# Last dense pass: the first norm's sums of squares by one wide Square on ScalarE and a reduce on VectorE

### What does this kernel compute?

```python
def _layernorm(x, axis=-1, eps=1e-05):
    m = jnp.mean(x, axis=axis, keepdims=True)
    v = jnp.var(x, axis=axis, keepdims=True)
    return (x - m) / jnp.sqrt(v + eps)

# layer 2
h = features @ W_neigh.T + b_neigh
...
s = (h + seg_sum) / jnp.maximum(cnt, 1.0)
z = jnp.concatenate([features, s], axis=-1) @ W_lin.T + b_lin
# layer 3
node_h = jax.ops.segment_prod(msg, dst, num_segments=N)
return _ssp(node_h @ W3 + b3)
...
x = _layernorm(x + _L2_gnn_ref(x, edge_index, ...), axis=-1)
x = _layernorm(x + _L3_gnn_ref(x, edge_attr_128, edge_weight, src, dst, ...), axis=-1)
```

### What does the change do?

The first norm's squares come from one Square over the group's 128x512 in PSUM, without an accumulator. VectorE adds them up by tile with a `tensor_reduce`, first of the wide operations in its step. The buffer of these squares gets two halves that alternate, and the second norm's squares a buffer of their own. The first deviation, the scaling, the add, the second norm and the store each come one step later.

```diff
-    squares = sb("squares", [128, 2, NT, 128])
+    squares, squares2 = sb("squares", [128, 2, NT, 128]), sb("squares2", [128, NT, 128])
...
-        return [(0, load), (6, store)], finish
+        return [(0, load), (7, store)], finish
...
-        def measure(g, k, r, size):
+        def square(g, k, r, size):
             p, t = size
-            s = k % 4
             act.wait_ge(sum_made, g + 1)
-            if reused(g, 1):
-                act.wait_ge(power_made, g)
-            for j in range(t):
-                last = act.activation(squares[0:p, 0, j, :], summed[s][0:p, j * 128:(j + 1) * 128], ACT.Square,
-                                      accum_out=power[0:p, s, j:j + 1])
-            last.then_inc(power_made, 1)
+            if reused(g):
+                act.wait_ge(power_made, g - 1)
+            act.activation(flat(squares[0:p, k % 2, 0:t, :]), summed[k % 4][0:p, 0:t * 128], ACT.Square) \
+                .then_inc(squared, 1)
...
-                last = act.activation(squares[0:p, 1, j, :], u2[0:p, s, j, :], ACT.Square,
+                last = act.activation(squares2[0:p, j, :], u2[0:p, s, j, :], ACT.Square,
...
-        return [(2, measure), (0, copy), (2, deviation), (4, measure2), (4, deviation2)], None
+        return [(2, square), (0, copy), (3, deviation), (5, measure2), (5, deviation2)], None
...
+        def reduce(g, k, r, size):
+            p, t = size
+            dve.wait_ge(squared, g + 1)
+            if reused(g, 4):
+                dve.wait_ge(dev_made, g - 3)
+            dve.tensor_reduce(power[0:p, k % 4, 0:t], squares[0:p, k % 2, 0:t, :], AX.X, ALU.add).then_inc(power_made, 1)
...
-        return [(3, invert), (5, invert2), (3, scale), (5, scale2), (3, add)], None
+        return [(4, invert), (6, invert2), (2, reduce), (4, scale), (6, scale2), (4, add)], None
```

More of the change, by code:

```diff
@@ L1061, in last_dense_stage @@
     x_in, stored = ([sem(f"{name}{k}") for k in range(LOADS)] for name in ("x_in", "stored"))
-    (row_made, x_turned, x_t_out, sum_made, power_made, dev_made, inv_made, y_made, u2_made, power2_made, dev2_made,
+    (row_made, x_turned, x_t_out, sum_made, squared, power_made, dev_made, inv_made, y_made, u2_made, power2_made, dev2_made,
      inv2_made, y2_made) = (sem(k) for k in (
-         "row_made", "x_turned", "x_t_out", "sum_made", "power_made", "dev_made", "inv_made", "y_made", "u2_made",
+         "row_made", "x_turned", "x_t_out", "sum_made", "squared", "power_made", "dev_made", "inv_made", "y_made", "u2_made",
          "power2_made", "dev2_made", "inv2_made", "y2_made"))
```

### Where does the old version spend its time?

The page is one execution under the profiler, slowest core; times in us unless marked ns, Lnnn a source line. Parts: engine busy times, 40 slices in busy tenths (PEclk is TensorE's granted clock), DMA queues, the critical chain, the costliest instruction groups (busy, mean ns, idle before and its releaser), DMA issues. The chain is left out here.

```text
span 2848.9 us, 37516 instructions
## 1 busy us (share of the span) xinstructions
PE 1480.2 (52%) x8318; PEld 1151.2 (40%) x8318; DVE 1803.9 (63%) x6426; ACT 1406.4 (49%) x4520; POOL 1368.4 (48%) x1281
## 2 busy tenths in 40 slices
PE   0188888855663666537772145554567665121211
PEld 0077777755562322236661135443333333111111
DVE  6665556646672999978885548888365556243444
ACT  0088888841112566649993259999222222111111
POOL 0044444447776888500005700000777775677776
PEclk9999999987886778769995569998786787555555
DMA  0167767755551111126663247776111111222211
GB/s 19 65 174 216 218 212 216 213 159 152 148 147 50 44 41 41 28 70 211 213 205 104 84 174 240 244 244 227 47 57 57 57 57 56 76 65 61 64 56 39
DMA packets 253793, 345.66 MB, mean 121 GB/s; under 512 B 34641, under 2 KB 163123, under 8 KB 253440
## 3 DMA queue, kind: packets, MB, share of 16 engines
q1 hardware_dynamic: 208224, 245.23, 26.6%
q0 software_dynamic: 45472, 99.40, 12.5%
HBM read 181.26 MB, written 166.88 MB: 122 GB/s over the span
## 5 line engine op out<-in xcount | busy, mean ns | idle before, releaser
L997 ACT ACTIVATE d_y<-d_u,d_shift,d_norm_inv 128x128 f32<-128x128 f32 (+1 forms) x782 | 319.8, 480 | 0.3
L1981 POOL DMA_INDIRECT e_xa<-x,by_start_own_at x98 | 109.2, 1114 | 381.1 <-SPq L1968 351.5
L707 POOL DMA_INDIRECT p_xs<-x,p_other_i x98 | 98.8, 1009 | 362.4 <-issue 224.2
L1855 POOL DMA_INDIRECT x<-e_y,by_end_store_at x98 | 96.3, 983 | 361.1 <-DVE e_y L614 335.2
L2248 PE MATMUL e_turned<-ident,e_message 128*128 128x128 f32 x98 | 26.9, 428 | 333.6 <-DVE e_product L2318 288.5
L952 PE MATMUL d_turned<-ident,d_x 128*128 128x128 f32 (+1 forms) x782 | 125.9, 285 | 119.0 <-DMA d_x<-x 118.3
L2274 ACT ACTIVATE e_size<-e_out_ps 128x512 f32<-128x512 f32 (+1 forms) x25 | 14.7, 588 | 328.0 <-PE e_out_ps L2260 328.0
L590 DVE BATCH_NORM_STATS2 d_norm_stats<-d_u 128x6 f32<-128x128 f32 (+1 forms) x782 | 170.7, 281 | 6.7
L1016 DVE SCALAR_TENSOR_TENSOR d_u<-d_summed,d_x 128x512 f32<-128x512 f32 x196 | 134.6, 687 | 55.6 <-ACT d_y L997 47.1
L614 DVE TENSOR_SCALAR e_y<-e_u,e_norm_moments,e_norm_inv 128x128 f32<-128x128 f32 x294 | 82.9, 358 | 121.9 <-ACT e_norm_inv L607 78.1
L2248 PEld LDWEIGHTS e_turned<-ident,e_message 128*128 128x128 f32 x98 | 17.4, 216 | 340.1 <-issue 246.9
(11 more groups left out here) (438 smaller groups left out, 5873.7 us busy)
## 6 DMA issues: line engine op xcount, KB each, us to landing
d_x<-x SPq DMA_DIRECT2D x291, 256.0 KB, 3.1
x<-d_y SPq DMA_DIRECT2D x194, 256.0 KB, 2.1
last<-d_both SPq DMA_DIRECT2D x97, 512.0 KB, 2.9
rows_d<-p_row SPq DMA_DIRECT2D x24, 776.0 KB, 5.2
p_dist_row<-weight_flat SPq DMA_DIRECT2D x24, 256.0 KB, 4.7
p_ea<-edge_attr SPq DMA_DIRECT2D x24, 256.0 KB, 3.6
factors<-e_rows SPq DMA_DIRECT2D x24, 256.0 KB, 2.5
x_ends<-e_y SPq DMA_DIRECT2D x24, 256.0 KB, 3.2
```

Of the source, the lines that this page charges most:

```text
L707: pool.indirect_dma_start(out=xs[:, k, j, :], out_offset=None, in_=t["x"], in_offset=bass.IndirectOffsetOnAxis(ap=other_i[:, g * GT + j:g ...
L997: last = act.activation(y[0:p, s, j, 0:128], u[0:p, s, j, :], ACT.Identity, scale=norm["inv"][0:p, s, j:j + 1], bias=shift[0:p, s, j:j + 1])
L1981: pool.indirect_dma_start(out=to[:, k, j, :], out_offset=None, in_=t["x2"], in_offset=bass.IndirectOffsetOnAxis(ap=numbers[:, g * GT + j:g ...
```

### What were the times without the change?

| what | value |
|---|---|
| median of 3 runs | 2843.57 us (2840.68 to 2847.3) |
| the profiled execution, its own time | 2850.73 us |
| its span in the profile | 2848.9 us |
| VectorE (DVE) busy in the span | 1803.9 us |
| ScalarE (ACT) busy in the span | 1406.4 us |
| copies of the last dense pass (L1121), first and last start | 1665.4 and 1976.3 us |

### Did it help?

Change in run time: +0.49%.

| | before | after |
|---|---|---|
| median of 6 runs | 2845.56 us (2840.68 to 2847.3) | 2858.22 us (2854.49 to 2863.37) |
| ratio to before, 95% interval | | 1.0049 (1.0034 to 1.0063) |
| the profiled execution's span | 2848.9 us | 2861.5 us |
| first to last copy of the pass | 311.0 us | 318.8 us |
| last copy to the last store's issue | 12.4 us | 16.8 us |

The changed kernel is 12.7 us slower. The profiled executions differ by 12.6 us, and the pass holds nearly all of it: 7.8 us between its first and last copy, and 4.4 us of longer drain behind that.

A forecast was written before the change was run, and what follows sets the result against it. The prediction took VectorE to become the bound in the last dense pass, 0.11 to 0.19 us a group above 3.21; over 98 groups 11 to 19 us, plus some 2 us drain: 2843.6 + 14 = 2857.5 us, range 2848 to 2868.

The forecast's parts named there:

- ScalarE is relieved: Last dense pass: swapping four Squares with accumulator reads for one wide Square takes ScalarE from 3.21 to about 2.7 us a group.
- VectorE becomes the bound: Last dense pass: a reduce of 0.60 to 0.68 us exceeds VectorE's idle 0.49 us, giving 3.32 to 3.40 us a group.
- A loop of load, transposes, copy, second Squares, Square, reduce and scalings: Last dense pass: a load waits behind a store needing the second scaling; 10.0 us per three groups, expected not to rule.
- The sum: Over 98 groups 11 to 19 us, plus some 2 us of drain; 14 us added to 2843.6 us.
- The drain: End of the last dense pass: the extra step of lag adds some 2 us.
- The way to the other side: One-operand reduce takes about 0.35 us, fits VectorE's idle time; group about 3.1 us, kernel near 2833 us; faster by over 0.2%: 0.08.

### Why the time was right and the bound was wrong

The forecast of 2857.5 us met the measured 2858.22 us, but for a wrong reason, and so by luck. The main cause of the measured 12.7 us is a loop through SyncE's queue: each load is issued behind a store that waits for VectorE's second scaling, and from that load to a later second scaling runs a chain that now holds the wide Square and the reduce. With one number changed in that queue's order (the store one step further back, so that loads go out one group earlier) the changed kernel took 2837.97 us, 0.2% less than the kernel before, while the same edit on the kernel before left it at 2841.4 us, no measurable difference.

- **ScalarE is relieved: right.** The forecast gave it 2.7 us a group after the change; when nothing held it up but a full VectorE it was busy 35.02 of 40 us, 2.74 us of a group of 3.13.
- **VectorE becomes the bound with 3.32 to 3.40 us a group: wrong, and the step that failed.** Its own need is 3.13 us, which it showed once the loads came earlier: it was busy 40.00 of 40 us, and a group took 3.13 us. That is less than the 3.22 us of the kernel before; VectorE's own work with the reduce does not cost the 12.7 us.
- **Why that term was too large.** It added the reduce to VectorE's busy time of 2.72 us a group before. That busy time was taken from an engine that waits once a group, and around a wait it counts ends of instructions that the next one would otherwise overlap: the two reciprocals of a group show 0.17 and 0.18 us there, but with VectorE never idle the next instruction starts 0.08 and 0.06 us after theirs. By such starts its old work takes 2.56 us and the reduce 0.57 us to the next start: 3.13 us. The forecast had 2.72 and 0.60 to 0.68.
- **A loop of load, transposes, copy, second Squares, Square, reduce and scalings at 3.34 us a group, which "should not rule": right in size, and it rules.** Measured were 3.33 us a group (and 10.0 us for three groups, the forecast's own figure, are 3.33 us each). The loop was priced correctly and then set aside without a reason: its price lay inside the 3.32 to 3.40 us that stood beside it as VectorE's work, a range about 0.2 us too high. That the two fell together is why the sum came out.
- **The sum.** The forecast's terms, 11 to 19 us for the groups and 2 us of drain, make 13 to 21 us; it took 14, at the low end, and gave no reason. Measured were 12.7 us: a group took 0.11 us more in the middle of the pass, but the pass from its first to its last copy only 7.8 us more, since its first 16 groups took no longer than before, and the drain 4.4 us more.
- **The test between the two.** With the reduce cut to 32 of 128 squares per row, 0.40 us a group came off VectorE's work, but the group fell only 0.10 us, to 3.23, and VectorE stood at 35.60 of 40 us: the kernel took 2842.77 us. With the loads two steps ahead as well it took 2798.82 us, against 2835.92 us with those loads and the whole reduce: there the 0.40 us came through in full, from 3.13 us a group to 2.73.
- **Where the loop comes from.** Before, the first sums of squares were needed on VectorE one step after ScalarE made them, and only as a finished deviation. The change lets VectorE's reduce wait for the Square of the same step, with its own scalings behind it, and the Square stands on ScalarE behind the copy that waits for the load. This is read from the engines' lists and the timeline; a reduce one step later, which would test it, was not tried. The later steps alone, with the old arithmetic, took 2844.8 us, the same as before.
- **The drain: said 2 us, was 4.4 us** from the last copy to the last store's issue (12.4 to 16.8 us). With the later steps alone it was 15.0 us, so the extra step accounts for 2.6 us of it.
- **The way to the other side that the forecast named, a reduce of 0.35 us, did not come:** the reduce took 0.65 to 0.68 us. The way that was really open was to give the loads a lead, and it makes the change worth about 0.2% instead of costing 0.5%.

That the wait sits ahead of the issue is what the trace shows: in the changed kernel the second scaling ended at 1811.61 us, the store that waits for it was issued at 1811.85, the load behind that 0.55 us later, and its data reached the transposes 3.10 us after that (3.19 us before the change). The Trainium skill, "DMA: Bandwidth & Descriptors", section "Anatomy of one DMA — SWDGE (gpsimd) path", notes that DMA engines do not wait on semaphores, and that a wait happens on the issuing sequencer before dispatch; the trace of SyncE's queue agrees, with the store's issue 0.24 us behind the end of the scaling.

### What carries over to other kernels?

When a change takes the bound away from one engine, price the next engine and every loop through a queue separately, and do not drop the one that comes out second when the two lie within 0.1 us of each other: the cheap way to tell them apart is to give the loads a lead and look whether the group shortens. In a queue that issues a load and a store in turn, as here, each load inherits the store's wait; a store one step further back gave the load a group of lead (2858.22 to 2837.97 us) and cost nothing that could be measured where the load was not in the way (2841.4 us, ratio 0.9994). A busy share near 97% with a small idle time left, 38.71 of 40 us here, is not yet a full engine: the same work at 40.00 of 40 us took 6% less time per group, 3.13 us for 3.33.

### What did the runs show that was not expected?

VectorE's busy time for the same instructions depends on whether it is held up. From 1720 to 1960 us it was busy 230.56 of 240 us in the changed kernel, 3.20 us of each group's 3.33; with the store one step further back it was busy all 240.00 us, 3.13 us a group. By the starts in the timeline, the stretch from the second reciprocal to the reduce fell from 0.23 us on average to 0.06, that between the two reciprocals from 0.12 to 0.08, and that from the reduce to the scaling from 0.60 to 0.57; the others moved by under 0.01 us. The mean of one reduce fell from 678 to 650 ns. In the changed kernel itself the 52 reduces that started later than 0.07 us after the second reciprocal's start took 685 to 687 ns, and the 20 that started right behind it 658 ns on average. So a reduce that had been held up shows the longer time; why is not shown.
